# Four graph layers on 64 graphs: inputs laid out by the host, and the first norm folded into the next projection

**Trace summary.** How to read it: one execution, slowest core, us unless ns; L and a number is a source line. 1 busy time by engine, 2 the same in 40 slices (tenths; PEclk the granted TensorE clock), 3 DMA queues, 4 the chain that set the end, 5 groups by cost and what they waited for, 6 DMA issues and landing times.

```text
span 1018.2 us, 19426 instructions
## 1 busy us (share of the span) xinstructions
PE 866.4 (85%) x6774; PEld 616.4 (61%) x6774; DVE 640.8 (63%) x1936; ACT 594.9 (58%) x1625; POOL 291.6 (29%) x367
## 2 busy tenths in 40 slices
PE   3878889989898989898999999898989897766442
PEld 3645647576666767675757676666767675544232
DVE  3243455464958586777777685859595766755544
ACT  2245656666666766766767676766667665743221
POOL 5120413050515142332424140505151421331010
PEclk8999898999999999999999999999999998888685
DMA  4000021112121212122221221121212021212100
GB/s 123 21 22 1 24 87 50 60 61 64 59 69 58 81 57 74 65 64 67 62 68 61 67 66 55 48 79 58 81 57 84 34 69 49 60 57 84 45 11 21
DMA packets 63239, 59.16 MB, mean 58 GB/s; under 512 B 5250, under 2 KB 55639, under 8 KB 62967
## 3 DMA queue, kind: packets, MB, share of 16 engines
q1 hardware_dynamic: 62358, 57.26, 17.6%
q0 software_dynamic: 304, 0.66, 0.3%
q10 hardware_dynamic: 480, 0.01, 0.0%
HBM read 40.74 MB, written 17.17 MB: 57 GB/s over the span
## 4 chain that ended last, share of the span: by engine, by line
PE 60%; DVE 23%; issue 7%; ACT 3%; POOL 2%; DMA 2%; SPq 1%; DVEq 0%; POOLq 0%; ACTq 0%
PE bankC L658 6%; PE bankB L633 4%; PE bankA L658 4%; DVE x L1175 3%; DVE stats L1164 2%; PE bankH L818 2%; PE bankD L543 2%; PE bankI L871 2%; PE bankB L612 2%; PE bankF L759 2%; PE bankH L543 2%; POOL rstd L483 2%; PE bankA L681 2%; PE bankG L760 2%; PE bankF L804 2%
## 5 line engine op out<-in xcount | busy, mean ns | idle before, releaser
L481 POOL TENSOR_SCALAR ve<-mv 128x4 f32<-128x4 f32 x64 | 20.6, 321 | 497.4 <-DVE mv L1169 496.2
L994 ACT ACTIVATE p<-zl,nm 128x128 f32<-128x128 f32 x244 | 94.6, 396 | 24.5 <-DVE nm L1268 24.4
L984 ACT ACTIVATE zl<-bankD,h1e 128x128 f32<-128x128 f32 x244 | 69.4, 368 | 35.1 <-PE bankD L725 32.5
L658 PE MATMUL bankC<-dd,w2T 128*128 128x128 f32 x544 | 78.3, 279 | 0.0
L633 PE MATMUL bankB<-h,tap2T 128*128 128x256 f32 x256 | 77.0, 399 | 0.7 <-ACT ea L936 0.7
L658 PEld LDWEIGHTS bankC<-dd,w2T 128*128 128x128 f32 x544 | 69.1, 189 | 4.1 <-issue 3.0
L483 POOL TENSOR_TENSOR rstd<-ve,half 128x4 f32<-128x4 f32 x64 | 68.3, 1067 | 5.3
L502 POOL TENSOR_TENSOR pieces<-rest,pieces 128x512 bf16<-128x512 f32 x32 | 36.4, 1158 | 80.7 <-ACT pieces L1047 80.7
L1290 DVE TENSOR_REDUCE nm<-bankF 128x4 f32<-128x512 f32 x64 | 44.0, 687 | 20.8 <-PE bankF L784 19.3
L1268 DVE TENSOR_REDUCE nm<-zl 128x4 f32<-128x512 f32 x61 | 41.5, 680 | 20.3 <-ACT zl L984 20.2
L994 ACT ACTIVATION_READ_ACCUMULATOR p<-zl,nm 128x1 f32 x244 | 47.5, 195 | 0.0
(11 more groups left out here) (353 smaller groups left out, 2478.0 us busy)
## 6 DMA issues: line engine op xcount, KB each, us to landing
turn_qk<-pieces SPq DMA_DIRECT2D x32, 384.0 KB, 3.1
kst<-turn_qk SPq DMA_DIRECT2D x64, 192.0 KB
qst<-turn_qk SPq DMA_DIRECT2D x64, 192.0 KB
x<-in_x SPq DMA_DIRECT2D x16, 256.0 KB, 3.0
adj<-in_adj SPq DMA_DIRECT2D x16, 256.0 KB, 3.4
out<-res SPq DMA_DIRECT2D x16, 256.0 KB, 3.6
kst<-turn_qk SPq DMA_DIRECT2D x32, 64.0 KB
qst<-turn_qk SPq DMA_DIRECT2D x32, 64.0 KB
```

Of the source, the lines that this page charges most:

```text
L658: last = mm(dst, weights, moving, start=b == 0, stop=b == last_b)
L984: last = a_(zls[lane(q, g)][:, h, :], bank1(q, g)[:, h, :], ACT.Prelu, bias=e1[:, g, h:h + 1], alpha=SLOPE)
L994: last = a_(p1s[lane(q, g)][:, h, :], zls[lane(q, g)][:, h, :], ACT.Exp, bias=nm1[:, g, h:h + 1], accum_out=den1[:, g, h:h + 1])
```

**Timings so far.**

| what | us |
|---|---|
| median of 3 runs | 1025.37 (1023.94 to 1028.61) |
| the profiled execution's own time | 1020.12 |
| its span on the core | 1018.2 |
| TensorE busy | 866.4 (85%) |
| VectorE busy | 640.8 (63%) |
| ScalarE busy | 594.9 (58%) |
| GpSimd busy | 291.6 (29%) |

**Reference program.**

```python
x = _layernorm(x + _L0(x, adj, ...))   # convolutions + messages + GRU gates
x = _layernorm(x + _L1(x, adj, W, a))  # graph attention, 4 heads
x = _layernorm(x + _L2(x, adj, ...))   # dot-product attention, 8 heads
x = _layernorm(x + _L3(x, adj, nodemask, ...))  # sigmoid attention

# _L0: xc = x transposed (features first)
h = relu(bn1(conv1(xc)))               # 1 tap
h = bn2(conv2(h))                      # 17 taps, padding 8
x_conv = relu(h + xc).T
s = x @ w_se.T + b_se
A = exp(-|s_n - s_m|**2) * adj
x_nmp = A @ relu(x @ w_msg.T + b_msg)
# GRU gates r, z, n from [x_conv, x_nmp] and x; result (1 - z) * n + z * x

# _L1
h = (x @ W).reshape(4 heads of 32)
e = leaky_relu(h @ a1 [rows] + h @ a2 [columns]), masked by adj
out = softmax(e) @ h
```

**Change tried.** kernel() transposes and packs the arrays on the host: x and adj features-first or transposed, taps and gates transposed, small weights in two packs (early, late), the identity as an input; the output is stored node-first and turned on the host. The transposes of weights, x and adj leave the device. The convolution loses its second level of differences. The first norm is folded into the four-head projection: the mean over features is taken out of the weights once, the projection reads the not yet normalised yT, and ScalarE multiplies by the reciprocal deviation as it copies. The normalised rows x1 are still made, for the residual. The one-time weight work is put between pieces of the first step. In two mask products, the identity and the mask trade places as stationary operand. RING becomes 7, and the orders of the pieces are others.

```diff
-            sp.dma_start(w2raw[:, :, :], ins["L0_gnn_conv2_w"]).then_inc(S["w_in"], 16)
...
+            sp.dma_start(early[:, :], ins["early"]).then_inc(S["w_in"], 16)
...
+                sp.dma_start(x0(q), ins["x"][:, q * QUAD:q * QUAD + QUAD, :]).then_inc(S["x_odd_in" if q % 2 else "x_even_in"], 16)
...
-                for f in range(2):
-                    g_.tensor_tensor(dd[:, f, :, :, 0:L].rearrange("p s g t -> p (s g) t"), halves[:, :, f:f + L, 0], halves[:, :, 0:L, 1],
-                                     ALU.subtract).then_inc(S["dd_r"], 1)
...
-                transposes(bA, x0).then_inc(S["x0T_ps"], 1)
...
-                transposes(bB, adj0).then_inc(S["adj0T_ps"], 1)
...
+                mm(bA[:, :, :], early[:, column(EARLY, "conv1")], x0(q), start=True, stop=True).then_inc(S["h1_ps"], 1)
...
+                if k <= PAIRS:
+                    last = mm(even, w2T[:, 2 * k, :], hd[:, 0, :, k:k + HALF], start=k == 0, stop=k == PAIRS)
...
+                    last = mm(odd, w2T[:, 2 * j + 1, :], hd[:, 1, :, j:j + HALF], start=j == 0, stop=j == PAIRS - 1)
...
-                transposes(bD, x1).then_inc(S["x1T_ps"], 1)
...
+                mm(bG[:, :, :].rearrange("p g n -> p (g n)")[:, 0:128 + 2 * H1], mean[:, :], w1e[:, :], start=True, stop=True).then_inc(S["centre_ps"], 1)
...
+                    v.tensor_tensor(w1e[:, :], w1e[:, :], bG[:, :, :].rearrange("p g n -> p (g n)")[:, 0:128 + 2 * H1], ALU.subtract).then_inc(S["centre_d"], 1)
...
-                    last = mm(he1[:, g, :], x1T[:, 2 * r + g, :], w1e[:, :], start=True, stop=True)
+                    last = mm(he1[:, g, :], yT[:, 2 * r + g, :], w1e[:, :], start=True, stop=True)
...
-                a_(h1e[:, 2 * r:2 * r + 2, :], he1[:, :, :], ACT.Copy).then_inc(S["h1x_r"], 1)
+                act.wait_ge(rstd_r[0], nth(q, 1, 1))
+                for g in range(2):
+                    last = a_(h1e[:, 2 * r + g, :], he1[:, g, :], ACT.Copy, scale=rstd[0][:, 2 * r + g:2 * r + g + 1])
+                last.then_inc(S["h1x_r"], 1)
...
-                v.tensor_copy(adjT[:, place(q):place(q, QUAD), :], bB[:, :, :]).then_inc(S["adj0T_r"], 1)
...
-                mm(dst[:, :, :], ident16[:, :], mask[:, place(q, g):place(q, g + 1), :].to_broadcast([128, H1, 128]), start=True, stop=False)
+                mm(dst[:, :, :], mask[:, place(q, g), :], ident16[:, :].unsqueeze(1).to_broadcast([128, H1, 128]), start=True, stop=False)
```

More of the change, by code:

```diff
@@ L44 @@
 HALF = N // 2
-QUARTER = N // 4
 H1 = 4
@@ L55 @@
 LAYERS = 4
-RING = 6
+RING = 7
 Q_PARTS = (0, 0, 0, 1, 1, 1, 2)
@@ L121, with column @@
 DEPTH = 1 + max(piece[1] for pieces in ORDERS.values() for piece in pieces)
[L124 to L128, removed]
+EARLY = dict(vectors=20, b_se=1, w_se=128, b_msg=128, conv1=128, msg=128)
+LATE = dict(W1=128 + 2 * H1, Wq=128, Wk=128, Wv=128, Wo=128, a=2 * H1 * D1, bo=128, b3=128, W3T=130, W3=128, att_b=1, nodes=GRAPHS)
+def column(pack, name):
+    names = list(pack)
+    first = sum(pack[n] for n in names[:names.index(name)])
+    return slice(first, first + pack[name])
 def nth(q, per, k):
@@ L150, in build @@
         bA, bB, bC, bD, bF, bG, bH, bI = bank
+        early = sb("early", [128, sum(EARLY.values())])
+        late = sb("late", [128, sum(LATE.values())])
         ident = sb("ident", [128, 128])
         ident16 = sb("ident16", [128, 128], BF16)
[L155 to L161, removed]
+        w2T = sb("w2T", [128, TAPS, 128])
         tap2T = sb("tap2T", [128, PAIRS, 128])
-        tap4T = sb("tap4T", [128, PAIRS // 2, 2, 128])
-        dd = sb("dd", [128, 2, 2, QUAD, HALF // 2 + PAD // 2])
         gateT = sb("gateT", [128, 9, 128])
[L166 to L169, removed]
+        wseT = early[:, column(EARLY, "w_se")]
+        nodeT = late[:, column(LATE, "nodes")]
+        col = early[:, column(EARLY, "vectors")]
         BN1G, BN1B, BN1M, BN1V, BN2G, BN2B, BN2M, BN2V, BIH, BHH, BQ, BK, BV, B3, A1, A2 = 0, 1, 2, 3, 4, 5, 6, 7, 8, 11, 14, 15, 16, 17, 18, 19
-        VECTORS = 20
-        bse = sb("bse", [35, 1])
+        bse = early[:, column(EARLY, "b_se")]
         sc = sb("sc", [128, 16])
         SC1, SH1, SC2, SH2, HBR, HBZ, TMP = 0, 1, 2, 3, 4, 5, 6
-        w1e = sb("w1e", [128, 128 + 2 * H1])
+        w1e = late[:, column(LATE, "W1")]
         w1, wa = w1e[:, 0:128], w1e[:, 128:128 + 2 * H1]
-        abc = sb("abc", [128, H1, 2 * D1])
+        abc = late[:, column(LATE, "a")].rearrange("p (h e) -> p h e", h=H1)
         aprod = sb("aprod", [128, 2 * H1, D1])
[L179 to L184, removed]
+        wq, wk, wv, wo = (late[:, column(LATE, name)] for name in ("Wq", "Wk", "Wv", "Wo"))
         cbc = sb("cbc", [128, 128])
@@ L298, in build @@
         rstd_r = [sem(f"rstd{i}_r") for i in range(LAYERS)]
[L300 to L303, removed]
+        FIRST_C = 7
+        POOL_C = 15
         graphs = range(QUAD)
@@ L328, in place, with x0 @@
             return QUAD * (q % RING) + g
-        def quad_of(name, first):
-            return ins[name][bass.ds(first, QUAD)].rearrange("g n d -> n g d")
+        def x0(q):
+            return x0T[:, QUAD * (q % 2):QUAD * (q % 2) + QUAD, :]
         LAST = QUADS + DEPTH - 1
@@ L421, in l3_close @@
                 sp.wait_ge(S["res_r"], nth(q, 1, 1))
-                sp.dma_start(out[bass.ds(q * QUAD, QUAD)].rearrange("g n d -> n g d"), res[:, :, :]).then_inc(S["out_w"], 16)
+                sp.dma_start(out[:, q * QUAD:q * QUAD + QUAD, :], res[:, :, :]).then_inc(S["out_w"], 16)
             run("SP", sp, dict(l0_transposes=l0_transposes, l2_fetch=l2_fetch, l2_parts=l2_parts,
@@ L475, in _ @@
             assert n_c[0] == POOL_C
-            gp.wait_ge(S["late_d"], LATE_D)
             def root(i, q):
                 gp.wait_ge(mv_r[i], nth(q, 1, 1))
+                if i == 0 and later(q):
+                    gp.wait_ge(S["h1x_r"], nth(q, 2, 0))
                 g_.tensor_scalar(ve[i][:, :], mv[i][:, :, 1], EPS, None, ALU.add).then_inc(ve_r[i], 1)
@@ L489, in l2_transposes @@
                     gp.wait_ge(S["x2d_r"], nth(q, 1, 0))
+                if q == 0:
+                    gp.wait_ge(S["third_d"], 3)
                 g_.tensor_tensor(x2c[:, :, :], x2[:, :, :], cbc[:, :].unsqueeze(1).to_broadcast([128, QUAD, 128]),
@@ L543, in transpose @@
                 return nc.tensor.transpose(o, i, ident[0:size, 0:size])
-            pe.wait_ge(S["pool_c"], EARLY_C)
-            pe.wait_ge(S["w_in"], 16 * 8)
-            for b in range(4):
-                for k in range(4):
-                    last = transpose(bank[b][:, k, :], w2raw[:, :, 4 * b + k])
-                last.then_inc(S["prep_ps"], 1)
-            transpose(bF[:, 0, :], w2raw[:, :, 16])
-            for k in range(3):
-                last = transpose(bF[:, k + 1, :], raw[:, k, :])
@@ L555, in _ @@
-            last.then_inc(S["prep_ps"], 1)
-            gates = [wihraw[:, c, b, :] for c in range(3) for b in range(2)] + [whhraw[:, c, :] for c in range(3)]
-            for b in range(2):
-                for k in range(4):
-                    last = transpose(bank[5 + b][:, k, :], gates[4 * b + k])
-                last.then_inc(S["prep_ps"], 1)
-            transpose(bI[:, 0, :], gates[8])
-            nc.tensor.transpose(bI[:, 1, 0:GRAPHS], maskraw[:, :], ident[0:GRAPHS, 0:GRAPHS])
-            pe.wait_ge(S["col_in"], 16 * 19)
@@ L564, in _ @@
-            nc.tensor.transpose(bI[:, 3, 0:VECTORS], rows[:, :], ident[0:VECTORS, 0:VECTORS])
-            nc.tensor.transpose(bI[:, 2, 0:3], wseraw[:, :], ident[0:3, 0:3]).then_inc(S["prep_ps"], 1)
-            pe.wait_ge(S["late_in"], 16 * 9)
-            pe.wait_ge(S["prep_d"], 2)
-            pe.wait_ge(S["late_d"], 2)
-            mm(bD[:, 0, 0:2], raw[:, 2, :], a12, start=True, stop=True)
-            mm(bD[:, 1, 0:2], spread[:, 1, :], a12, start=True, stop=True)
-            mm(bD[:, 2, :], spread[:, 0, :], wo[:, :], start=True, stop=True).then_inc(S["late_ps"], 1)
@@ L573, in _, with weights_once @@
-            pe.wait_ge(S["prep_d"], 7)
-            pe.wait_ge(S["prep_a"], 4)
-            pe.wait_ge(S["late_d"], LATE_D)
+            pe.wait_ge(S["w_in"], 16)
+            pe.wait_ge(S["ident_in"], 16)
+            def weights_once():
+                pe.wait_ge(S["late_in"], 16)
+                pe.wait_ge(S["pool_c"], FIRST_C)
+                pe.wait_ge(S["wa_d"], 3)
+                mm(bG[:, :, :].rearrange("p g n -> p (g n)")[:, 0:128 + 2 * H1], mean[:, :], w1e[:, :], start=True, stop=True).then_inc(S["centre_ps"], 1)
+                pe.wait_ge(S["spread_d"], 2)
+                mm(bI[:, 0, 0:2], late[:, column(LATE, "W3")], a12, start=True, stop=True)
+                mm(bI[:, 1, 0:2], spread[:, 1, :], a12, start=True, stop=True)
+                mm(bI[:, 2, :], spread[:, 0, :], wo[:, :], start=True, stop=True).then_inc(S["third_ps"], 1)
@@ L604, in l0_messages @@
                 for g in graphs:
-                    last = mm(bA[:, g, :], x0T[:, g, :], w2T[:, 18, :], start=True, stop=True)
```

(173 more changed lines are left out.)

175 lines of the change are left out of this document (47 added, 128 removed), and 77 rows, old and new, of the table ORDERS.

**Forecast.** The prediction took TensorE to bound the kernel, busy 51.05 of 54.16 us in a steady step. Its sum was 1025 - 16 (start) - 14 (steady steps) - 2 (filling and draining) = 993 us, range 974 to 1011 us.

**Effect.** Faster: a run takes 4.3% less time than it did.

The changed kernel takes 982.22 us (median of 4 runs, 978.31 to 982.44) against 1024.65 us for the kernel before in the same session; the ratio is 0.957, with a 95% interval of 0.954 to 0.961. The profiled execution took 982.44 us, with a span of 980.7 us against 1018.2. (The medians are 42.4 us apart and the two traces 37.5 us, as the traced execution of the kernel before was 4.5 us faster than its median.) TensorE is busy for 850.7 us (866.4 before), VectorE 598.1 (640.8), ScalarE 575.7 (594.9), GpSimd 253.9 (291.6).

A forecast was written before the change was run, and what follows sets the result against it.

The forecast's parts named there:

- 16 us for the start: Before the steady steps: host-laid weights and fewer small loads let the first projection begin earlier, saving about 16 us.
- 14 us for the steady steps: In the steady steps: fewer waits save about 1 us a step, over some 14 steps 14 us.
- 2 us for filling and draining: In filling and draining: shorter chains save 2 us.
- the first projection at 9 to 10 us: At the start: the first projection begins at 9 to 10 us instead of 25.94 us.
- all of it on the path: At the start: the whole saving of about 16 us shortens the kernel's time.
- 1.3 us of removed transposes: In a steady step: TensorE loses three groups of four transposes, 0.44 us each, so 1.3 us.
- 1.4 us of wider filters: In a steady step's convolution: 17 filters of 256 columns cost TensorE 1.4 us more than 26 of 128.
- About 1 us a step: In a steady step: the gain expected from waits, with VectorE, ScalarE and GpSimd also losing work, about 1 us.
- the projection that no longer waits for the normalised rows: In a steady step: the first projection reads yT directly, so a wait of 0.9 us goes.
- The rival of the prediction: In steady steps: waiting for GpSimd's scale holds bankD; with worse order, 2.2 us a step more, 1040 us; slower: chance 0.04.
- the 3.1 us of idle time: In a steady step: TensorE's idle time, 3.1 us, is all that a better order could give back.

**Why the prediction was right, and where its terms were off.**

The prediction was 993 us with a range of 974 to 1011; the kernel took 982.22 us against 1024.65 us before. The direction and the two places of the gain, the start and the steady step, were right. The terms were off in size, partly in opposite directions: the prediction took off 16 us for the start, 14 us for the steady steps and 2 us for filling and draining; the traces show 14.4, 22.0 and 1.1 us.

The main cause of the outcome: of 37.5 us of span, 22.0 us were won from quad to quad, as a steady step shrank from 54.15 to 52.34 us, and 14.4 us were won before the first gate of layer 0. Of the 1.81 us a step, 1.13 belong to the work that was removed; with all of the old work put back into the changed kernel, a step took 53.47 us. The other 0.68 us came with the new order of the pieces; that run also kept a ring of 7 places, the traded mask operands and the changed buffers, so the order's own part is not shown apart from these. The gain at the start is read from the chain before: TensorE's first transposes waited for loads until 9.64 us, and the first ones of x another 5.73 us, until 24.00, for VectorE's preparation of the weights. No run put the old start back alone.

The start. The prediction had the first projection at 9 to 10 us and so 16 us saved. It began at 4.51 us, 21.4 us earlier than before, but "all of it on the path" failed: 7.1 us were given back by the first gate. That the term came out near is luck, two errors that cancel. The distances and the filter sums of the first quad took 2.06 and 5.75 us instead of 1.13 and 3.31, as TensorE ran at its lower level, which makes 3.4 us; a table load of ScalarE, now on the chain with 1.28 us, and slower operations of VectorE make 2.2 us, and the wider convolution most of the rest. With four transposes ahead of the first projection (in the run with eight more per quad) these two pieces still took 2.05 and 5.09 us, so why the level stayed low, and how much of the 7.1 us can be had back, is open.

The work of a step. The prediction took TensorE for the bound, so that a step changes by what TensorE gains or loses, and let 1.3 us of removed transposes cancel against 1.4 us of wider filters. The transposes were sized rightly in TensorE's time, but not as a share of the step: eight of them put back added 0.87 us of TensorE work and 0.38 us to the step, for they stand where TensorE waits for VectorE anyway. The convolution was mis-sized: with the old one put back TensorE had 0.78 us less work, not 1.4, and the step became 0.20 us longer, because TensorE then waited 0.8 us for what follows its three sums on VectorE. So the return to 17 wide filters, counted as a loss, was a small gain.

The waits. "About 1 us a step" from waits was near the 0.89 us by which TensorE's idle time fell, but the mechanism named for it, the projection that no longer waits for the normalised rows, was not shown: with the fold alone undone the kernel took 989.13 us and a step 0.49 us more, about the 0.44 us of its four transposes. There TensorE waits 0.8 us for the copy of the transposed rows, and the wait of 0.7 us for the operand of the distances is gone, which reads as the one wait hidden behind the other. What the prediction left out is VectorE's run from the last gate to the operand of the distances, 14.6 us before and 11.9 us after, nearly without a gap; from its beginning to the start of the distances a step lost 2.70 us, and the rest of it became 0.89 us longer. The new order moved three operations from ahead of that operand to behind it, and the copy of adj is gone from the run.

The rival of the prediction, that the scale for the projected values would hold the bank and a worse order would follow, did not occur: in the steady step after the change no wait for the copied values is left.

The order can't be told apart from the work completely. With the old orders fitted into the changed kernel it took 1053.44 us, slower than before the change: after four waits close together TensorE's granted clock was 0.56 for 7.46 us of a step. With 12 transposes added at that place, 1.3 us of useless work, the clock stayed at 1.00 and the kernel took 1023.12 us. The prediction let an order be worth the 3.1 us of idle time at most; through the clock the old orders cost 5.7 us a step. An order fits the work that it was made for, and the 0.68 us were measured with the old work in the new order.

**What to carry to other kernels.**

When the busiest engine is at 95% of a step, look at which engine sets the other 5%. Here it was a long run of VectorE, so that eight transposes added to TensorE inside that run cost less than half of their duration (0.38 us of 0.87), and an order that puts VectorE operations behind the result that TensorE waits for came with 0.68 us a step. After removing work from a fixed order, make the order again: the old one turned a gain of 4% into a loss of 3%. And work that looks wasteful between waits may be what keeps the clock up: 12 useless transposes a step made that kernel 30 us faster.

**What the runs showed of the hardware.**

TensorE's clock fell within a steady step in which it was busy for 94% of the time, in the changed kernel with the old orders. It came after four waits of 0.37, 0.73, 1.28 and 0.20 us within 5.6 us; TensorE then ran at a granted clock of 0.56 for 7.46 us although it had no idle time there. With transposes in those waits, which left waits of 0.37, 0.29, 0.40 and 0.21 us, it did not fall. The Trainium skill's page "TensorE: Matmul & The Clock Gate", section "HAM oscillation — how this bites in real kernels", tells of such a loss where waits for loads recur in a loop. The trace shows the loss too, but with several short waits for VectorE and ScalarE, the longest 1.28 us, in the place of one long wait for loads.

The same page's section "Part 4: PE-mode transpose" says that the full clock doesn't engage for transposes, since they don't count as busy time of TensorE in the same way. The run with 12 added transposes, at a granted clock of 1.00, does not bear that out for this kernel's transposes of float32.

The granted clock in the records read 1.00 over the first 24.6 us of the changed kernel, while pieces there took 2.06 us that take 1.13 us at the full level; durations of identical pieces are the safer evidence there.
